# The last store of a mixed-residual kernel cut into seven transfers

### What does this kernel compute?

```python
h = gelu(cond @ W0 + b0)
h = gelu(h @ W1 + b1)
att = softmax(h @ W2 + b2)
agg_w = einsum('bk,koi->boi', att, weight[..., 0])
agg_b = att @ bias_k
out = x + einsum('boi,bih->boh', agg_w, x) + agg_b[:, :, None]
```

### Which lines change?

The first quad of the last eight gets a transfer of its own (128 partitions of 8 KB). The other quad is stored by six transfers, of 112, 8, 4, 2, 1 and 1 partitions, each with a semaphore of its own, all issued by ScalarE one behind the other. The waits ahead of them are as before; ScalarE waits for the six new semaphores at the end.

```diff
+    ENDS = (0, P - 16), (P - 16, P - 8), (P - 8, P - 4), (P - 4, P - 2), (P - 2, P - 1), (P - 1, P)
...
+        end_stored = [sem(f"end_stored{k}") for k in range(len(ENDS))]
...
                 act.wait_ge(straight_free, 2 * n + 2 + 2)
                 act.wait_ge(crossed_free, 2 * n + 2 + 2)
-                act.dma_start(out_eights[n], slot(n)).then_inc(stored[n % SLOTS], 16)
+                if n < EIGHTS - 1:
+                    act.dma_start(out_eights[n], slot(n)).then_inc(stored[n % SLOTS], 16)
+                else:
+
+                    act.dma_start(out_eights[n, :, 0, :], slot(n)[:, 0, :]).then_inc(stored[n % SLOTS], 16)
+                    for k, (first, end) in enumerate(ENDS):
+                        act.dma_start(out_eights[n, first:end, 1, :], slot(n)[first:end, 1, :]).then_inc(end_stored[k], 16)
+            for k in range(len(ENDS)):
+                act.wait_ge(end_stored[k], 16)
             for n in range(EIGHTS - SLOTS, EIGHTS):
                 act.wait_ge(stored[n % SLOTS], 16 * (n // SLOTS + 1))
```

### What does the profiler show before the change?

The page is one execution under the profiler, slowest core; times in us unless marked ns, Lnnn a source line. Parts: engine busy times, 40 slices in busy tenths (PEclk is TensorE's granted clock), DMA queues, the critical chain, the costliest instruction groups (busy, mean ns, idle before and its releaser), DMA issues.

```text
span 163.4 us, 1633 instructions
## 1 busy us (share of the span) xinstructions
PE 122.7 (75%) x562; PEld 60.9 (37%) x562; DVE 95.7 (59%) x88; ACT 74.5 (46%) x70; POOL 99.1 (61%) x104
## 2 busy tenths in 40 slices
PE   0469304999999999999999999999999999200000
PEld 0246202444444454444545444444545454000000
DVE  2016992077776677776777766777767777600000
ACT  0350000066765666655676655767556666500000
POOL 1016208088888788888888887888888883000000
PEclk9999955699999999999999999999999999955555
DMA  5999999999999999999999999999999999999995
GB/s 167 398 392 423 423 425 421 417 423 421 425 431 427 425 429 427 425 423 427 431 425 429 427 423 429 431 423 429 431 421 429 433 421 429 431 423 429 431 425 213
DMA packets 9465, 67.47 MB, mean 413 GB/s; under 512 B 756, under 2 KB 1270, under 8 KB 1270
## 3 DMA queue, kind: packets, MB, share of 16 engines
q1 hardware_dynamic: 4656, 33.63, 49.8%
q10 hardware_dynamic: 4806, 33.82, 49.1%
HBM read 33.89 MB, written 33.55 MB: 413 GB/s over the span
## 4 chain that ended last, share of the span: by engine, by line
PE 73%; DVE 7%; DMA 3%; POOL 2%; ACT 1%; issue 1%; DVEq 0%; POOLq 0%
PE psum L345 69%; DMA cond_sb<-in_cond_dram 3%; DVE blocks L270 2%; DVE blocks L273 2%; DVE ring L286 2%; POOL staged_blocks L175 2%; PE psum L329 1%; ACT L209 1%; PE psum L315 1%; PE psum L303 0%; PE psum L299 0%; PE psum L297 0%; PE psum L301 0%; DVE blocks L279 0%; PE psum L310 0%
## 5 line engine op out<-in xcount | busy, mean ns | idle before, releaser
L345 PE MATMUL psum<-staged_x,staged_blocks 64*128 64x512 f32 x512 | 113.0, 601 | 9.1 <-POOL staged_blocks L175 9.1
L286 DVE TENSOR_SCALAR ring<-psum,bias_mixed 64x1024 f32<-64x1024 f32 x64 | 82.1, 1283 | 34.9 <-PE psum L345 34.4
L219 ACT ACTIVATE ring<-psum,bias_mixed 64x1024 f32<-64x1024 f32 x64 | 71.0, 1110 | 59.6 <-PE psum L345 59.2
L345 PEld LDWEIGHTS psum<-staged_x,staged_blocks 64*128 64x128 f32 x512 | 54.2, 190 | 67.7 <-issue 67.7
L169 POOL COPY staged_x<-ring 128x2048 f32<-128x2048 f32 x32 | 60.4, 1889 | 2.1 <-DVE att_blocks L254 2.1
L175 POOL TENSOR_SCALAR staged_blocks<-blocks,sample_mask 128x128 f32<-128x128 f32 x64 | 39.1, 623 | 24.6 <-PE psum L345 17.8
L158 POOL COPY bias_wide<-bias_sets 8x128 f32<-8x128 f32 x2 | 0.5, 281 | 9.6 <-DMA bias_sets<-in_L_cond_bias_k_dram 9.6
L293 PE MATMUL psum<-identity,cond_sb 128*128 128x128 f32 x1 | 0.5, 477 | 6.3 <-DMA cond_sb<-in_cond_dram 6.3
L329 PE MATMUL psum<-wsets,att_blocks 32*128 32x256 f32 x32 | 4.1, 631 | 0.0
L270 DVE STREAM_TRANSPOSE blocks<-psum 128x1024 f32<-128x1024 f32 x2 | 3.7, 1910 | 0.2 <-PE psum L329 0.2
L273 DVE STREAM_TRANSPOSE blocks<-psum 128x1024 f32<-128x1024 f32 x2 | 3.6, 1865 | 0.0
(11 more groups left out here) (31 smaller groups left out, 12.6 us busy)
## 6 DMA issues: line engine op xcount, KB each, us to landing
out_dram<-ring ACTq DMA_DIRECT2D x16, 2048.0 KB, 26.4
ring<-in_x_dram SPq DMA_DIRECT2D x15, 2048.0 KB, 23.2
ring<-in_x_dram SPq DMA_DIRECT2D x2, 1024.0 KB, 6.3
wsets<-in_L_cond_weight_dram ACTq DMA_DIRECT2D x1, 128.0 KB, 8.5
cond_sb<-in_cond_dram ACTq DMA_DIRECT2D x1, 64.0 KB, 5.5
w_sb<-in_L_cond_W_dram SPq DMA_DIRECT2D x1, 64.0 KB
w_sb<-in_L_cond_W_dram ACTq DMA_DIRECT2D x1, 64.0 KB
b_sb<-in_L_cond_b_dram ACTq DMA_DIRECT2D x2, 0.5 KB
```

The lines of the kernel that those rows point to most:

```text
L219: last = nc.scalar.activation(place(g, i, 1 - i), out_row(g, i, 1 - i), ACT.Identity, bias=bias_mixed[half(1 - i), 1, g:g + 1])
L286: last = nc.vector.tensor_scalar(place(g, i, i), out_row(g, i, i), bias_mixed[half(i), 0, g:g + 1], None, ALU.add)
L345: last = nc.tensor.matmul(psum[:, k * H + b * BANK:k * H + (b + 1) * BANK], staged_blocks[half(i), p, ri, :, :, :].rearrange("p e u q -> p ...
```

### What were the times without the change?

| what | value |
|---|---|
| time, median of 3 runs | 164.72 us (164.36 to 164.76) |
| the profiled execution | 164.92 us, its span 163.4 us |
| TensorE matmul busy | 122.7 us, 75% of the span |
| GpSimd / VectorE / ScalarE busy | 99.1 / 95.7 / 74.5 us |
| moved by DMA over the span | 67.47 MB, mean 413 GB/s |
| load queue (q1) / store queue (q10), share of 16 engines | 49.8% / 49.1% |

### Did it help?

Change in run time: +0.34%.

| | before | changed |
|---|---|---|
| time, median of 8 runs each | 164.76 us (164.36 to 164.93) | 165.25 us (164.92 to 165.72) |
| profiled execution, its span | 164.92 us, 163.4 us | 165.49 us, 164.0 us |

The ratio is 1.0034, with a 95% interval of 1.0022 to 1.0047: slower by 0.56 us by the ratio, 0.49 us between the medians.

The account below looks back on a forecast made before the run. The prediction took the DMA engines alone as the bound: 1.2 us more on the loaded engine, nearly cancelled by ending where the straggler had, gave 0 to +0.5 us. It forecast 165.0 us, range 164.2 to 166.3.

Parts of the forecast that it names:

- The stretch is bound by DMA and the issues are hidden: At the last stores: DMA engines alone bound the kernel; six more issues of 0.38 us hide in 18 us of transfers.
- One engine gets all the small pieces, 12 rows for 8, at 0.31 us each: Last quad's pieces: if all start at the same engine, it gets 4 x 0.31 = 1.2 us more, plus five small packets.
- The loaded engine ends about where the straggler did, so 0 to 0.5 us: Kernel's end: an ordinary loaded engine ends about 162.5 us, where the straggler ended before; likeliest sum 0 to +0.5 us.
- If the straggler is one of the eight engines that lose a row, it gains 0.3 us: Kernel's end: a relieved straggler gains 0.3 us, nearly cancelling; if the loaded engine finished early, 164.3 us. Chance of faster 0.17.
- That only the shares count: Last stores: what the change moves is each engine's share, 7 rows instead of 8, then pieces reaching 8, 4, 2, 1, 1 engines.

### Why the kernel became slower, and where the prediction held

The kernel took 165.25 us against 164.76, ratio 1.0034 (1.0022 to 1.0047). The main cause lies in the transfers that now end it, small pieces on neighbouring partitions, unequally shared among the DMA engines: with the new waits put where they cost nothing, these transfers still took 1.0049 of before (1.0030 to 1.0069), while pieces of 112 and 16 partitions, equally shared, took 0.9993 (0.9983 to 1.0003). The second cause is the place of the waits, worth 1.0020 (1.0007 to 1.0033) where it alone was changed. The two don't add. Putting the waits right in the changed kernel made it no faster, so how much of its median is waits stays open.

**The stretch is bound by DMA and the issues are hidden: right.** The last issue ended at 146 us, the queue was full to 160.5 us, and seven transfers on spread partitions with equal shares cost 1.0004 (0.9995 to 1.0014).

**One engine gets all the small pieces, 12 rows for 8, at 0.31 us each: right.** Eight single rows landed one behind the other in steps of 0.312 us. The Trainium skill, "DMA: Bandwidth & Descriptors", section "Why a DMA increments its semaphore by 16 and not by 1", has the rule: a transfer uses the largest number of engines up to 16 that divides its slowest dimension on both sides, and the lowest-numbered ones. The trace agrees as far as it can, with 32 more small packets and one chain for all single rows; no record here carries an engine's number.

**The loaded engine ends about where the straggler did, so 0 to 0.5 us: right in direction and size, with a part for this engine that was too small.** (The straggler is the one engine that ended long after the others in before.) In the profiled execution the loaded engine landed its last row at 163.583 us, 0.30 us behind the straggler and 0.22 us behind before's last landing. In two other traces of the same transfers it was done at 163.320 and 162.859 us. The prediction put both ends near 162.5 us. Before's straggler moved its last row until 162.97 us; the loaded engine moved its own until 163.24 us, in the other two traces until 162.97 and 162.51. Its place varies from execution to execution, so one sum for it says little. With the partitions spread and the waits folded into the last instructions, the unequal shares took 1.0022 (1.0011 to 1.0034), and in that trace 0.14 us of it were waits. That the kernel's 0.49 us still fell within 0 to 0.5 us is in part luck: in the profiled execution 0.35 of 0.57 us came from waits, for which the sum had nothing.

**If the straggler is one of the eight engines that lose a row, it gains 0.3 us: it isn't one of them.** Its part of the 112 partitions landed at 162.963 us, and 0.318 us later the last part of the 8-partition piece did; nothing of the 4-partition piece landed behind that. So the straggler is among the second four of the engines: it had its row taken away and given back, and kept its time (163.281 us, 163.367 in before).

**That only the shares count: this step was missing two terms.** The first is the wait list. The changed kernel waits for six new semaphores ahead of ten old ones. In the built program two waits share an instruction, and the wait for the last single row fell into the third of eight. Five satisfied ones ran behind it, 77 ns each, 0.385 us; the gap from the last landing to the end grew from 0.06 to 0.41 us. That was 0.35 of the 0.57 us between the two spans. With no transfer changed and only the last store's wait moved inward, the kernel before took 165.07 us against 164.79.

The second is that small transfers on neighbouring partitions slow each other. No 8 KB row took over 309 ns at the end of before; in the changed kernel three did (up to 398 ns), and in other traces of its transfers up to 1119 ns. Six pieces of neighbours with equal shares took 1.0041 (1.0025 to 1.0056), six pieces with every fourth or eighth partition 1.0004. With the neighbours an engine with rows of 606, 1039 and 531 ns ended 0.56 us behind the straggler and so set the end. The Trainium skill, "SBUF — State Buffer", section "Door 1: The DMA port swizzle", says that DMA bandwidth depends on how many of SBUF's 16 ports the partitions reach, and that sixteen neighbours reach four. The direction agrees. But spreading the partitions spread the rows in DRAM as well, and no run here tells the two sides apart; and 112 partitions followed by one piece of sixteen neighbours had no long row.

What stays open: how much of the changed kernel's loss is the loaded engine and how much the neighbours (at most 1.0022 without neighbours, 1.0049 with them, intervals 1.0011 to 1.0034 and 1.0030 to 1.0069). In its profiled execution the neighbours cost nothing at the end: in all three traces of its transfers the last ten rows of the engine that ended last took 309 ns each. That long rows make its longer executions longer is therefore likely from the equal pieces, but not shown, as none of those from 165.55 us upwards was profiled.

### What carries over to other kernels?

A transfer cut into pieces isn't shared as the whole was: at the end of a kernel, give each piece a number of partitions that divides by sixteen, and don't let pieces that follow each other lie on neighbouring partitions. Put the wait that is released last into the last wait instruction, and look at the built order, for two waits may share one instruction. And before moving work off the engines that finish late, find out which ones they are.

### What did the hardware show that was not expected?

- Satisfied wait instructions of ScalarE follow each other 77 ns from start to start. Five of them behind the last landing took longer (0.385 us) than the row that they followed (0.309 us).
- One DMA engine ends long behind all others wherever all have equal shares and no row is long: 0.88 us behind the next in before (163.367 against 162.491), 0.74 us in the kernel of 112 and 16. It moves its rows at the common rate, 0.306 us from start to start over its last 29 rows in before, so it isn't slow at the end, it has more left. Why stays open.
- From the start of the last small packet to its landing a store took 0.34 to 0.49 us over the traces (before 0.404, changed 0.344).
